# The first projection turn of an attention step placed behind the transposes of probabilities and values

## What was changed

In the order lists of TensorE and ScalarE the entry "first" moves from ahead of "pT" (probabilities) to behind "v" (values). VectorE's list stays.

```diff
@@ ScalarE @@
-                    [("exp", LAG - 1), ("first", 0), ("pT", LAG - 1), ("v", LAG - 1), ("pos", 0), ("ctxT", LAG),
+                    [("exp", LAG - 1), ("pT", LAG - 1), ("v", LAG - 1), ("first", 0), ("pos", 0), ("ctxT", LAG),
                      ("second", 0), ("features", 0)])
@@ TensorE @@
-                    [("content", SCORE_LAG), ("first", 0), ("pT", LAG - 1), ("v", LAG - 1), ("pos", 0), ("ctxT", LAG),
+                    [("content", SCORE_LAG), ("pT", LAG - 1), ("v", LAG - 1), ("first", 0), ("pos", 0), ("ctxT", LAG),
                      ("features", 0), ("context", LAG - 1), ("second", 0), ("after", 0)])
```

## What the kernel has to compute

```python
xh = xn.reshape(b, s, H, Dh)
q = xh @ Wq + bq
k = xh @ Wk + bk
v = xh @ Wv + bv
p = pe @ Wp
content = jnp.einsum('bqhd,bkhd->bhqk', q + u_bias, k)
pos_score = jnp.einsum('bqhd,khd->bhqk', q + v_bias, p)
pos_score = _rel_shift(pos_score)
score = (content + pos_score) / jnp.sqrt(jnp.float32(e))
attn = jax.nn.softmax(score, axis=-1)
ctx = jnp.einsum('bhqk,bkhd->bqhd', attn, v).reshape(b, s, e)
return ctx @ Wo + bo
```

## Where the time went without the edit

| | before |
|---|---|
| median of 3 runs | 748.0 us (747.76 to 748.67) |
| the profiled execution | 752.41 us, span 750.7 us, mean granted clock 0.88 |
| TensorE matmuls busy | 619.0 us (82%) |
| VectorE busy | 391.0 us (52%) |
| ScalarE busy | 251.6 us (34%) |
| GpSimd busy | 146.0 us (19%) |
| one query or key projection in the chain (L1616) | 0.54 to 0.55 us |
| one output projection in the chain (L1612) | 1.01 us |
| VectorE's key evictions, 110 to 285 us (L1150) | 23.5 us, 48 operations of 551 ns |

### Profiler output for the unedited kernel

How to read it: one execution, slowest core, us unless ns; L and a number is a source line. 1 busy time by engine, 2 the same in 40 slices (tenths; PEclk the granted TensorE clock), 3 DMA queues, 4 the chain that set the end, 5 groups by cost and what they waited for, 6 DMA issues and landing times.

```text
span 750.7 us, 11483 instructions
## 1 busy us (share of the span) xinstructions
PE 619.0 (82%) x3952; PEld 494.6 (66%) x3952; DVE 391.0 (52%) x926; ACT 251.6 (34%) x565; POOL 146.0 (19%) x192
## 2 busy tenths in 40 slices
PE   3987689888898798999897579969029999999991
PEld 2753367666676676777675446659029999999991
DVE  5344665777877749888875832252302222222224
ACT  0045255445553455555443321133002212112120
POOL 2020243333222312111111200020530000000075
PEclk9975689999998979999988877765559999999997
DMA  9600233332322103500000070000535555455534
GB/s 345 227 0 1 44 60 58 61 58 54 56 56 45 29 1 154 197 1 1 0 1 1 0 297 40 0 0 1 188 119 196 165 196 186 165 197 165 196 113 160
DMA packets 55334, 71.95 MB, mean 96 GB/s; under 512 B 39900, under 2 KB 47742, under 8 KB 50016
## 3 DMA queue, kind: packets, MB, share of 16 engines
q1 hardware_dynamic: 53000, 65.22, 28.0%
q0 software_dynamic: 1920, 5.51, 2.2%
q10 hardware_dynamic: 360, 0.52, 0.2%
HBM read 52.54 MB, written 18.70 MB: 95 GB/s over the span
## 4 chain that ended last, share of the span: by engine, by line
PE 60%; DVE 18%; issue 8%; POOL 6%; ACT 3%; DMA 3%; SPq 0%; DVEq 0%; POOLq 0%; ACTq 0%
PE ps L1887 10%; PE ps L1898 9%; PE ps L1595 4%; DVE tm L1150 4%; PE ps L1681 4%; PE ps L1493 4%; PE ps L1587 3%; PE ps L1555 2%; POOL hT L719 2%; POOL sorted_rows L706 2%; PE ps L1616 2%; PE ps L1612 2%; PE ps L1849 2%; PE ps L1774 2%; PE ps L1767 2%
## 5 line engine op out<-in xcount | busy, mean ns | idle before, releaser
L1887 PEld LDWEIGHTS ps<-yT,moe_w 128*128 128x128 f32 x768 | 91.7, 196 | 2.8 <-issue 1.7
L1887 PE MATMUL ps<-yT,moe_w 128*128 128x128 f32 x768 | 92.1, 279 | 1.1 <-ACT yT L960 1.1
L1898 PE MATMUL ps<-moe_w,yT 128*128 x384 | 86.7, 379 | 0.0
L1898 PEld LDWEIGHTS ps<-moe_w,yT 128*128 128x128 f32 x384 | 71.2, 190 | 8.7
L1681 PE MATMUL ps<-tm,moe_w 128*128 128x272 f32 x288 | 74.7, 407 | 0.8 <-DVE tm L1220 0.8
L1450 DVE TENSOR_SCALAR yT<-ps,yT 128x128 f32<-128x128 f32 x96 | 27.0, 344 | 88.5 <-PE ps L1887 88.5
L960 ACT ACTIVATE yT<-ps 128x256 f32<-128x256 f32 x24 | 9.2, 383 | 167.3 <-PE ps L1876 167.3
L1681 PEld LDWEIGHTS ps<-tm,moe_w 128*128 128x128 f32 x288 | 55.3, 197 | 12.6 <-DVE tm L1220 1.2
L640 POOL TENSOR_TENSOR moe_w<-moe_w 68x544 f32<-68x544 f32 x32 | 38.6, 1205 | 99.8 <-DVE moe_w L1134 99.8
L719 POOL DMA_INDIRECT hT<-sorted_out,posu x17 | 16.1, 949 | 165.3 <-DMA sorted_out<-yT 160.4
L1459 DVE TENSOR_TENSOR yT<-ps,wi 128x256 f32<-128x256 f32 x24 | 10.2, 424 | 63.9 <-PE ps L1898 63.9
(11 more groups left out here) (217 smaller groups left out, 1157.4 us busy)
## 6 DMA issues: line engine op xcount, KB each, us to landing
moe_w<-in_moe_w SPq DMA_DIRECT2D x32, 1024.0 KB, 4.8
shift<-moe_w SPq DMA_DIRECT2D x32, 146.6 KB
moe_w<-shift SPq DMA_DIRECT2D x32, 144.5 KB
moe_w<-in_patches SPq DMA_DIRECT2D x4, 864.0 KB, 12.1
sorted_rows<-moe_w SPq DMA_DIRECT2D x3, 1024.0 KB, 8.1
sorted_out<-moe_w SPq DMA_DIRECT2D x3, 1024.0 KB, 11.4
yT<-sorted_rows SPq DMA_DIRECT2D x24, 128.0 KB, 2.2
sorted_out<-yT SPq DMA_DIRECT2D x24, 128.0 KB, 1.7
```

What stands on the lines that cost most here:

```text
L1887: ins = pe.matmul(ps[:, 2 * (i % 2) + j // 4, j % 4 * P:(j % 4 + 1) * P], w1[i % W1_BUFS][:, c * FF + j * P:c * FF + (j + 1) * P], xT[i % ...
L1898: ins = pe.matmul(ps[:, 4 + i % 2, 0:D], hid[i % 2][:, j], moe_w[:, bass.ds(e * WE + C * FF + j * D, D)], start=(j == 0), stop=(j == FJ - 1))
```

## Forecast, written ahead of the run

TensorE, in program order, was taken to set the attention loop's pace, 22.2 us per four steps. Key 4.3, query 3.9, output 6.6 and row 3.9 sum to +18.7 us, giving 766 us, with 758 to 771 at 8 in 10.

## Timing with the edit

Change in run time: +3.1%.

| | before | after |
|---|---|---|
| median | 747.88 us (747.37 to 748.67, 4 runs) | 771.03 us (768.17 to 773.51, 4 runs) |
| span of the profiled execution | 750.7 us | 770.8 us |
| mean granted clock in it | 0.88 | 0.87 |

The ratio is 1.0307, with a 95% interval of 1.0265 to 1.035: slower. In a later set of runs on one chip the same two kernels had medians of 752.18 and 773.12 us (11 and 6 runs), a ratio of 1.026 (1.0209 to 1.0311).

The account below looks back on a forecast made before the run.

Parts of the forecast that it names:

- The main cause: Attention loop: the first turn fills time TensorE would wait anyway and loses that shadow behind the transposes, +18.7 us in sum.
- The price of one step: Attention loop: added time per step, +0.65 us for query, about 0.95 output, about 0.55 row, 0.7 key.
- The key turn: Key steps: projection 0.55 + 0.22 us later, the eviction with it, about 0.05 lost to an addition; +0.7 each, 4.3 together.
- The query turn: Query steps: probabilities fill the bank wait, but the projection (0.55 us) comes onto the path; +0.65 us each, 3.9 together.
- That the transposes hurry nothing: Attention loop: transposes moved ahead gain no time, as each waits for another engine or is needed only later.
- the strongest way to a faster kernel: Query steps: probabilities in the 1.14 us wait shorten six steps by 0.55 us, ending at 745 us; chance of faster 0.03.
- That ScalarE's order is a side matter: Query steps: ScalarE's eviction after the late projection ends about when the positions do; no separate size given.
- The number of steps that pay: Attention loop: 6 key, 6 query, 7 output and 7 row steps in which both pieces occur, +18.7 us in sum.
- The granted clock: More idle gaps could lower the granted clock; no term in the sum, only the upper side of the range, to 771 us.
- That TensorE works in program order: Attention loop: TensorE works in program order and sets the pace, four steps taking 22.2 us.

## Looking back

### Why the prediction was right in its cause and mis-sized in two terms

**The main cause.** The first turn of a step was work that TensorE did while it would have waited anyway: for VectorE's normalisation of the context, for ScalarE's exponentials, or ahead of VectorE's long key eviction. Behind the transposes of probabilities and values it stands after those waits and adds itself to the path. Four steps of the loop took 25.0 us at full clock in place of 22.2. Over 69 executions of this and the neighbouring kernels, span was fitted against mean granted clock; at equal clock the changed kernel is 15.7 us (±1.6) longer. With the turn put between the two transposes, so ahead of the wait for the normalisation again, the query and output steps took 6.74 and 5.50 us, as in the kernel before (6.75 and 5.49). With the row and key turns left ahead of both transposes, their steps took 4.40 and 5.54 us, also as before. These two runs show the cause.

**The price of one step** was forecast at 0.65, 0.95, 0.55 and 0.7 us for query, output, row and key turns, 2.85 us for four steps. Measured were 0.76, 0.92, 0.60 and 0.53 us, 2.8 together. The four are independent: with query and output turns moved alone these steps had the same lengths, and the other two kinds those of before. The key turn was mis-sized because VectorE's addition hid more of the delay than the 0.05 us assumed: in the kernel before, one projection ended 1.57 us behind the start of the content scores and its eviction, held by the addition, began at 1.80; in the kernel after it began at 2.31, so 0.5 us later for a projection that came 0.7 later. The query turn cost 0.76 us because besides the projection (0.46 us in the chain of the kernel after) the transposed context no longer followed the positions directly: it waited 0.12 us and then took 0.31 in the chain, where it took 0.12 before.

**That the transposes hurry nothing** held. Moved ahead, those of the probabilities did fill the 1.14 us wait of the query step, which was the strongest way to a faster kernel. But the values still waited until VectorE had normalised, now for 1.93 us in one stretch in place of 1.14 and 0.22. They began 3.47 us behind the start of the content scores before and 3.49 after, so the normalisation did not move.

**That ScalarE's order is a side matter** was argued only for the query turn. With ScalarE's list changed alone the kernel was 5.2 us (±1.4) slower at equal clock. With TensorE's changed alone it was 20.4 us (±2.1) slower, more than with both. So the two don't add: ScalarE's order has to follow TensorE's.

**The number of steps that pay failed.** The sum took 6 key, 6 query, 7 output and 7 row steps and came to 18.7 us. Query step 9 (counted from 0, one step for each sequence), output step 10 and row step 35 cost 0.06, 0.01 and 0.01 us. In steps 9 and 10 the values did not wait for the normalisation before the change, as the timeline of the kernel before shows:

```profile
117.35 0.38 PE L1563 MATMUL ps<-ident,yT 128*68 128x128 f32 x2
...
123.15 0.38 PE L1563 MATMUL ps<-ident,yT 128*68 128x128 f32 x2
```

VectorE's work on finished rows (statistics and scaling), which stands ahead of the normalisation in later steps, 0.6 us of it in the chain of a query step, begins only in step 11:

```profile
128.43 0.74 DVE L1160 BATCH_NORM_STATS2 bn<-moe_w 128x6 f32<-128x256 f32 x2
```

So in step 9 the normalisation was done when projection and probabilities were; after the change TensorE waited for it 1.24 us, hardly more than the 1.14 us for the bank before. In step 10 TensorE waited for nothing either way. That the missing work of VectorE is the reason is argued from these rows and not tested. In row step 35 a later wait for ScalarE's exponentials took the cost up: the next probabilities waited 1.12 us for them before and 0.27 after, and started 5.57 and 5.58 us behind the content scores. A query step more (5) lay in a stretch at half clock and can't be read. With 4 query, 6 output, 6 row and 6 key steps the measured prices make 3.0 + 5.5 + 3.6 + 3.2 = 15.3 us, beside 15.7 (±1.6) at equal clock.

**The granted clock was left out of the sum**, and named only as the reason for the upper end of the range. Its mean was 0.8842 before (28 executions) and 0.8724 after (10). By the fitted slope, 4.5 us for 0.01, these 0.0118 are worth 5.3 us, and the fit so splits the 21.0 us between the mean spans into 15.7 of schedule and 5.3 of clock. The two misses, 3 us too many and 5 too few, partly cancel. That 766 us came near the 771.03 measured is in part luck, and the median was at the very edge of the range, 758 to 771.

That TensorE's waits bear on the clock was tested in one direction. With filler matmuls in the waits of query and output steps the changed kernel's mean clock was 0.8916, and it took 766.31 us in place of 773.12, with more work. That the longer waits brought the clock down is not shown: with the query and output turns moved alone, which makes these two waits as long as in the changed kernel, the mean clock was 0.886 (4 executions), not under the 0.884 of the kernel before. The Trainium skill (TensorE: Matmul & The Clock Gate, "Why this matters for your kernels") advises against idle gaps of TensorE between bursts of matmuls, since they bring the lower clock back, and it means longer gaps than any single wait here; the runs agree in direction only, 0.89 in the loop without the fillers and 0.97 with them.

**That TensorE works in program order,** so that the turn can't slip into the wait by itself, held. TensorE's values at 165.83 us ended a wait of 1.93 us, and the query projection, which needed nothing of that normalisation, began at 166.08. The Trainium skill (PSUM — Partial Sum Buffer, "Engine vs sequencer instructions") states that matmuls start and complete in program order; by that rule, the trace agrees.

What remains open: the first pair of medians differed by 23.1 us, 2 more than the 21.0 of the mean spans, and the clocks of those runs of the kernel before are not known. Nor was it settled why the clock fell more in the changed kernel, and why it falls in some rounds of the loop and not in others with the same waits. Kernels whose row and key steps also waited longer (0.58 and 1.22 us) had the lower means, 0.8724 and, with TensorE's list changed alone, 0.8715 (4 executions); no run moved only those two turns.

### What to carry to other kernels

In an engine that works in program order, ask of each independent piece which wait it stands ahead of. Here a piece ahead of a wait for another engine cost nothing, since it was shorter than that wait; behind it, it cost 0.5 to 0.9 us, about its own length, even though the order looked equally good by data dependence. Count for the sum only the steps in which that wait exists in the trace, since the first and last rounds of a pipelined loop can lack it: here 22 steps paid of the 26 counted, three were seen to cost nothing, and one can't be read. And where a change makes TensorE's waits longer, give the granted clock a place in the range, and compare the kernels at equal clock before a difference of a few microseconds is put down to the schedule.

### What the runs showed of the hardware

- More work made a kernel faster: 14 fillers of about 1.6 us each, laid into waits, took 6.8 us off the median (773.12 to 766.31 us). The mean granted clock rose from 0.8724 to 0.8916, and at equal clock the kernel with fillers is about 2 us longer.
- A stage with the same instructions in all kernels varied with its own clock, and this did not follow the clock of the loop ahead of it. The feed-forward stage took 162.9 us at 0.92 in the changed kernel (loop at 0.91), 160.6 us at 0.94 both in the kernel before (loop at 0.94) and with TensorE's list changed alone (loop at 0.89), 159.0 us at 0.95 with fillers (loop at 0.97) and 156.4 us at 0.97 with query and output turns moved alone (loop at 0.96), each in one execution.
- Waits of up to 1.93 us in each query step and 1.13 us in each output step did not always bring the lower clock: with those two turns moved alone the loop ran at 0.96, and with the row and key turns moved as well at 0.91 and 0.89 in two executions.
- The mean granted clock of one and the same kernel varied from 0.876 to 0.897 between executions, and its time from 743.96 to 756.73 us along with it. A line over all executions, 4.5 us for 0.01 of clock, showed what the medians alone did not: 750.47 against 750.78 us is "same", and yet 3.3 us (±1.5) of schedule.
